# Turning the normalised x of two batches with VectorE and DMA, and a new order of the first batch's loads

## What was changed

Batches 2 and 3 (`TURN = 2` and up) are no longer transposed by TensorE. ScalarE writes xn in another order into `xm`, VectorE transposes it within 32x32 blocks into `xq`, and 16 DMAs of SyncE's queue move the blocks to their places in `xT`. High and low part are then made from `xT` in SBUF, in one instruction each and later in the batch. In the first batch x's first two tiles come as two loads on two queues; the negations of `rou_lo` 2 and 3 go from VectorE to GpSimd; the gathers of the first tile are issued before the load of `down_hi`; `down_lo` comes in two parts. The statistics of batch 1 are all taken ahead of the router's search. In every batch `coefs` of a tile comes behind the first basis product instead of ahead of it. The very last unit works in halves of 256 columns, and the last mixed tile is transposed ahead of the recurrence's projection of that tile instead of behind it.

```diff
+        TURN = 2
+        Q = 32
+        NQB = P // Q
...
+        def move(eng, i, c):
+            eng.dma_start(xT[c * Q:(c + 1) * Q].rearrange("p k (t s) -> p (k t) s", s=P)[:, :, i * Q:(i + 1) * Q],
+                          xq[i * Q:(i + 1) * Q].rearrange("p k t s -> p (k t) s")[:, :, c * Q:(c + 1) * Q]
+                          ).then_inc(xT_loaded, 16)
...
-            sp.dma_start(x_sb[0][:, 0:HT], x_v[0][:, 0:HT]).then_inc(x_half_loaded, 16)
+            sp.dma_start(x_sb[0][:, 0], x_v[0][:, 0]).then_inc(x_tile_loaded[0], 16)
...
             for b in range(NB):
+                if TURN <= b + 1 < NB:
+                    sp.wait_ge(xq_ready, b + 2 - TURN)
+                    for i in range(NQB):
+                        for c in range(NQB):
+                            move(sp, i, c)
...
             for w in range(2, 2 * NU):
-                pool.wait_ge(rouneg2_ready, w - 1)
+                pool.wait_ge(rouhi_loaded[w], 16)
+                nc.gpsimd.tensor_scalar(rou_lo[:, w], rou_hi[:, w].bitcast(fp32), -1.0, 0.0, ALU.mult, ALU.add).then_inc(rouneg2_ready, 1)
+                wait_apart(pool, rouneg2_ready, w - 1)
                 rou_rest(w)
-            nc.gpsimd.dma_start(down_hi[:], down_w).then_inc(downhi_loaded, 16)
             pool.wait_ge(table_stored, 16)
             for b in range(NB):
                 pick(b, 0)
+                if b == 0:
+                    nc.gpsimd.dma_start(down_hi[:], down_w).then_inc(downhi_loaded, 16)
                 pick(b, 1)
                 if b == 0:
-                    pool.wait_ge(downneg_ready, 1)
-                    nc.gpsimd.dma_start(down_lo[:], down_w, accum_op=ALU.add).then_inc(downlo_loaded, 16)
+                    for g in range(2):
+                        pool.wait_ge(downneg_ready, g + 1)
+                        nc.gpsimd.dma_start(down_lo[:, DOWN[g]], down_w[:, DOWN[g]], accum_op=ALU.add).then_inc(downlo_loaded[g], 16)
...
+            sc.dma_start(x_sb[0][:, 1], x_v[0][:, 1]).then_inc(x_tile_loaded[1], 16)
...
+            def high_turned(b):
+                sc.wait_ge(xT_loaded, turned(b))
+                nc.scalar.activation(xT_hi[b % 2][:], xT[:], ACT.Copy).then_inc(xhi_ready, 2)
...
+                    else:
+                        nc.scalar.activation(xm[:, :, j], x_sb[b % 2][:, j].rearrange("p (k s) -> p k s", k=KC), ACT.Identity,
+                                             bias=offset[:, j:j + 1], scale=rstd[:, j:j + 1]).then_inc(xm_ready, 1)
...
                     sc.wait_ge(downhi_loaded, 16)
-                    nc.scalar.activation(down_lo[:], down_hi[:].bitcast(fp32), ACT.Copy, scale=-1.0).then_inc(downneg_ready, 1)
+                    down_negate(0)
                     unit_act(0, 0, 1)
+                    down_negate(1)
...
                 unit_act(b, 3, 0)
                 take_mixedT(b, 2)
-                unit_act(b, 3, 1)
+                if TURN <= b + 1 < NB:
+                    high_turned(b + 1)
                 if b < LAST:
+                    unit_act(b, 3, 1)
                     take_mixedT(b, 3)
                     take_logits(b + 1)
                 else:
+                    half_act(0)
+                    half_act(1)
                     take_mixedT(b, 3)
...
+            def low_turned(b):
+                dve.wait_ge(xhi_ready, 2 * b + 2)
+                nc.vector.tensor_tensor(xT_lo[b % 2][:], xT[:], xT_hi[b % 2][:].bitcast(fp32), ALU.subtract).then_inc(xlo_ready, 2)
+
+            def turn(b):
+                dve.wait_ge(xm_ready, (b - TURN + 1) * NT)
+                nc.vector.transpose(xq[:].rearrange("p k t s -> p (k t s)"), xm[:].rearrange("p k t s -> p (k t s)")).then_inc(xq_ready, 1)
...
             def mix(b, j, u):
                 basis_mul(b, j, u)
+                if u == 0:
+                    coefs(b, j)
...
                 mix(b, 0, 0)
+                if 0 < b < LAST:
+                    turn(b + 1)
                 mix(b, 0, 1)
...
                 mix(b, 3, 0)
                 mixed_low(b, 2)
-                mix(b, 3, 1)
+                if TURN <= b + 1 < NB:
+                    low_turned(b + 1)
+                if b < LAST:
+                    mix(b, 3, 1)
+                else:
+                    half_mix(0)
+                    half_mix(1)
...
             def router(b):
                 for j in range(NT):
-                    if j % HT == 0:
+                    if b < TURN and j % HT == 0:
                         pe.wait_ge(xT_ready, b * 2 + j // HT + 1)
+                    elif b >= TURN and j == 0:
+                        pe.wait_ge(xT_loaded, turned(b))
...
                 elif j == NT - 1:
+                    if b == LAST:
+                        mix_transpose(b, j)
                     pe.wait_ge(act_ready[0], b * NT + NT)
                     pe.wait_ge(basis_ready[0], b * NT + NT)
...
-                if b == LAST and j == NT - 1:
-                    mix_transpose(b, j)
...
-                if b < LAST:
+                if b + 1 < TURN:
                     pe.wait_ge(shaact_ready, b * DC + 2)
                     transposes(b + 1, 0)
                     transposes(b + 1, 1)
...
-                unit(b, 3, 1)
+                if b < LAST:
+                    unit(b, 3, 1)
+                else:
+                    last_unit()
```

More of the change, by code:

```diff
@@ L90, in layer_kernel @@
         xn = sb("xn", [P, NT, H])
+        xm = sb("xm", [P, KC, NT, P])
+        xq = sb("xq", [P, KC, NT, P])
         xT_hi = [sb(f"xT_hi{p}", [P, KC, T], fp32r) for p in range(2)]
@@ L146, in layer_kernel @@
         sums_ps = wide[1]
+        half_gate_ps = [gate_ps[1][:, 0:FW // 2], wide[0][:, 0:FW // 2]]
+        half_up_ps = [up_ps[1][:, 0:FW // 2], wide[1][:, 0:FW // 2]]
+        TURN = 2
+        Q = 32
+        NQB = P // Q
         HALF = T // 2
@@ L150, in layer_kernel @@
         LAST = NB - 1
-        x_half_loaded = sem("x_half_loaded")
+        x_tile_loaded = [sem(f"x_tile_loaded{j}") for j in range(T // P // 2)]
         x_loaded = [sem(f"x_loaded{b}") for b in range(NB)]
@@ L159, in layer_kernel @@
         downhi_loaded = sem("downhi_loaded")
-        downlo_loaded = sem("downlo_loaded")
+        downlo_loaded = [sem(f"downlo_loaded{g}") for g in range(2)]
         small_loaded = [sem(f"small_loaded{w}") for w in range(3)]
@@ L181, in layer_kernel @@
         xt_ready = sem("xt_ready")
+        xm_ready = sem("xm_ready")
+        xq_ready = sem("xq_ready")
+        xT_loaded = sem("xT_loaded")
         xhi_ready = sem("xhi_ready")
@@ L228, in layer_kernel @@
         basis_ready = [sem(f"basis_ready{u}") for u in range(NU)]
+        half_gate_ready = sem("half_gate_ready")
+        half_up_ready = sem("half_up_ready")
+        half_act_ready = sem("half_act_ready")
+        half_basis_ready = sem("half_basis_ready")
         mix_steps = sem("mix_steps")
@@ L236, in layer_kernel @@
         out_stored = [sem(f"out_stored{j}") for j in range(NT)]
+        DOWN = (slice(0, DC), slice(DC, 2 * DC + 1))
         MIX = NK * NT
@@ L246, in layer_kernel @@
         shup_ps = [[aux, proj]] + [[up_ps[1], wide[0]]] * LAST
-        xt_ps = [[aux, proj]] + [wide] * LAST
+        xt_ps = [[aux, proj]] + [wide] * (TURN - 1)
         router_ps = [aux] + [wide[0]] * LAST
@@ L254, in coefs_at, with turned @@
             return NT * b + k
+        def turned(b):
+            return 16 * NQB * NQB * (b - TURN + 1)
         def rstd_at(b, k):
@@ L371, in rou_negate, with down_negate @@
                 nc.scalar.activation(rou_lo[:, w], rou_hi[:, w].bitcast(fp32), ACT.Copy, scale=-1.0).then_inc(rouneg_ready, 1)
+            def down_negate(g):
+                nc.scalar.activation(down_lo[:, DOWN[g]], down_hi[:, DOWN[g]].bitcast(fp32), ACT.Copy,
+                                     scale=-1.0).then_inc(downneg_ready, 1)
             def take_logits(b):
@@ L426, in unit_act, with half_act @@
                 nc.scalar.activation(act[u][:], gate_ps[u][:], ACT.Silu).then_inc(act_ready[u], 1)
+            def half_act(h):
+                sc.wait_ge(half_gate_ready, h + 1)
+                nc.scalar.activation(act[1][:, h * FW // 2:(h + 1) * FW // 2], half_gate_ps[h], ACT.Silu).then_inc(half_act_ready, 1)
             def take_mixedT(b, j):
@@ L434, in normalise @@
                 for j in range(NT):
-                    nc.scalar.activation(xn[:, j], x_sb[b % 2][:, j], ACT.Identity, bias=offset[:, j:j + 1],
-                                         scale=rstd[:, j:j + 1]).then_inc(xn_ready, 1)
+                    if b < TURN:
+                        nc.scalar.activation(xn[:, j], x_sb[b % 2][:, j], ACT.Identity, bias=offset[:, j:j + 1],
+                                             scale=rstd[:, j:j + 1]).then_inc(xn_ready, 1)
+                    else:
+                        nc.scalar.activation(xm[:, :, j], x_sb[b % 2][:, j].rearrange("p (k s) -> p k s", k=KC), ACT.Identity,
```

(64 more changed lines are left out.)

## What the kernel has to compute

```python
xn = layernorm(x)                                        # x: 4 x 512 x 256
# recurrence
i, f, g = xn @ Wi.T, xn @ Wf.T, xn @ Wg.T
gate = sigmoid(f);  v = silu(i) * (1 - gate)
o[t] = gate[t] * o[t-1] + v[t]                           # along the 512 tokens
o = o * rsqrt(mean(o*o) + 1e-5) * gnorm_w * g * sigmoid(g)
rec = o @ Wo.T
# experts: top 4 of 128; an expert is a mix of 8 shared basis slices of 128 channels
probs = softmax(xn @ w_router);  topk_p, topk_idx = top_k(probs, 4)
topk_w = topk_p / (sum(topk_p) + 1e-8)
basis = silu(xn @ w_gate) * (xn @ w_up)                  # tokens x 8 x 128
p = amplitudes[..., 0]**2 + amplitudes[..., 1]**2;  mix = p / (sum(p) + 1e-8)
mixed = einsum('tek,tki->tei', mix[topk_idx], basis)
routed = sum over e of topk_w * expert_scale[topk_idx] * (mixed @ w_down)
shared = (silu(xn @ shared_w_gate) * (xn @ shared_w_up)) @ shared_w_down
out = x + rec + routed + shared
```

## Baseline

| | |
|---|---|
| time, median of 3 runs | 203.32 us |
| time of the profiled execution | 203.32 us |
| its span in the trace | 201.5 us |
| TensorE matmuls busy | 195.5 us (97%) |
| VectorE busy | 161.2 us (80%) |
| ScalarE busy | 103.8 us (52%) |
| GpSimd busy | 87.9 us (44%) |
| granted TensorE clock, mean | 1.0 of full speed |
| TensorE's waits: for the identity at the start | 1.5 us |
| for the first tile's last mixing step | 0.6 us |
| for the experts' low weights | 0.3 us |
| for the first basis of the second tile | 0.3 us |
| for the first rstd | 0.2 us |

### One profiled run, no edit

One profiled execution on the slowest core, in us unless ns is written; L12 is line 12 of the kernel. 1 busy time (PEld: TensorE's weight loads), 2 busy tenths in 40 slices (PEclk: granted clock), 3 DMA queues, 4 the chain that ended last, 5 costly groups with the idle time before them and its releaser, 6 DMA issues.

```text
span 201.5 us, 3153 instructions
## 1 busy us (share of the span) xinstructions
PE 195.5 (97%) x1056; PEld 166.1 (82%) x1056; DVE 161.2 (80%) x452; ACT 103.8 (52%) x211; POOL 87.9 (44%) x94
## 2 busy tenths in 40 slices
PE   6999998999999999999999999999999999999994
PEld 6799875888898888888898888888899888888883
DVE  2898968999787897978777988897688478897774
ACT  2487998443239697125119699214417787121120
POOL 1717878654005887800003788730001787740000
PEclk9999999999999999999999999999999999999999
DMA  3999974401004000000005000000001000000001
GB/s 118 371 408 163 207 203 63 72 12 22 26 29 133 2 2 3 3 29 2 26 0 162 2 3 2 3 1 29 26 3 55 3 2 3 4 1 29 6 21 52
DMA packets 9232, 11.62 MB, mean 58 GB/s; under 512 B 3200, under 2 KB 7424, under 8 KB 9216
## 3 DMA queue, kind: packets, MB, share of 16 engines
q0 software_dynamic: 3488, 5.77, 14.0%
q1 hardware_dynamic: 5152, 5.51, 8.1%
q10 hardware_dynamic: 576, 0.14, 0.3%
HBM read 9.32 MB, written 2.10 MB: 57 GB/s over the span
## 4 chain that ended last, share of the span: by engine, by line
PE 80%; DMA 8%; POOL 5%; DVE 4%; issue 2%; ACT 1%; DVEq 0%; POOLq 0%
PE gate_ps L900 20%; PE up_ps L900 20%; PE wide L819 12%; PE proj L826 10%; PE up_ps L819 4%; PE gate_ps L819 4%; DMA rou_hi<-routed_w 3%; PE wide L842 3%; DMA picked<-mix_table,rank 3%; POOL picked L312 2%; PE up_ps L826 2%; POOL rou_lo L319 2%; DVE mixed L651 2%; DMA x_sb<-x 2%; PE wide L834 1%
## 5 line engine op out<-in xcount | busy, mean ns | idle before, releaser
L312 POOL DMA_INDIRECT picked<-mix_table,rank x64 | 69.4, 1084 | 77.6 <-DVE rank L564 59.5
L426 ACT ACTIVATE act<-gate_ps 128x512 f32<-128x512 f32 x32 | 19.1, 598 | 62.7 <-PE gate_ps L900 62.7
L651 DVE SCALAR_TENSOR_TENSOR mixed<-basis,coef,mixed 128x128 f32<-128x128 f32 x112 | 39.5, 353 | 4.0
L636 DVE TENSOR_TENSOR basis<-act,up_ps 128x512 f32<-128x512 f32 x32 | 21.9, 685 | 13.2 <-ACT act L426 13.2
L900 PE MATMUL gate_ps<-rou_hi,xT_hi 128*128 128x512 f32 x64 | 26.6, 416 | 0.7 <-DMA rou_lo<-routed_w 0.3
L900 PE MATMUL gate_ps<-rou_hi,xT_lo 128*128 128x512 f32 x64 | 25.4, 397 | 0.0
L900 PE MATMUL up_ps<-rou_hi,xT_hi 128*128 128x512 f32 x64 | 25.3, 395 | 0.0
L900 PE MATMUL up_ps<-rou_hi,xT_lo 128*128 128x512 f32 x64 | 25.3, 395 | 0.0
L900 PE MATMUL up_ps<-rou_lo,xT_hi 128*128 128x512 f32 x64 | 25.2, 393 | 0.0
L900 PE MATMUL gate_ps<-rou_lo,xT_hi 128*128 128x512 f32 x64 | 25.1, 392 | 0.0
L900 PEld LDWEIGHTS gate_ps<-rou_hi,xT_hi 128*128 128x128 f32 x64 | 12.0, 188 | 4.0 <-issue 1.5
(11 more groups left out here) (209 smaller groups left out, 467.5 us busy)
## 6 DMA issues: line engine op xcount, KB each, us to landing
rou_hi<-routed_w POOLq DMA_DIRECT2D x4, 512.0 KB, 7.5
rou_lo<-routed_w POOLq DMA_DIRECT2D x4, 512.0 KB, 7.9
out<-out_sb SPq DMA_DIRECT2D x16, 128.0 KB, 1.8
x_sb<-x SPq DMA_DIRECT2D x3, 512.0 KB, 4.3
picked<-mix_table,rank POOLq DMA_INDIRECT x64, 2.4
rec_st<-rec_w SPq DMA_DIRECT2D x3, 256.0 KB, 5.8
down_hi<-down_w POOLq DMA_DIRECT2D x1, 640.0 KB, 11.5
down_lo<-down_w POOLq DMA_DIRECT2D x1, 640.0 KB, 6.2
```

The source lines that it names most:

```text
L312: nc.gpsimd.indirect_dma_start(picked[:, j, e], None, table, bass.IndirectOffsetOnAxis(rank8[:, j, e:e + 1], 0)).then_inc(picked_loaded[j] ...
L426: nc.scalar.activation(act[u][:], gate_ps[u][:], ACT.Silu).then_inc(act_ready[u], 1)
L636: nc.vector.tensor_tensor(basis[u][:], act[u][:], up_ps[u][:], ALU.mult).then_inc(basis_ready[u], 1)
L651: nc.vector.scalar_tensor_tensor(m[:], basis[u][:, k * P:(k + 1) * P], c, m[:], ALU.mult, ALU.add).then_inc(mix_steps, 1)
```

## Timing with the edit

The kernel now needs 1.2% more time.

The changed kernel takes 205.1 us (median of 8 runs) against 203.26 us before (8 runs on the same chip). The ratio is 1.0121 with a 95% interval of [1.0095, 1.0146]. So it is slower, by about 1.8 us. Five of its runs lie from 204.8 to 205.1 us and three from 206.7 to 207.1; the profiled one is a 204.9. The medians differ by 0.9%; the ratio is higher because it takes in the three high runs.

What follows compares the result with a forecast made beforehand. TensorE was taken to set the time, busy for 97% of the span. The terms -1.7 - 0.2 + 0.6 + 0.3 = -1.0 us gave 202.3 us, range 200.4 to 204.6 us.

Steps and rivals of the forecast that it cites:

- I put the sum ... at -0.2 us: First batch: earlier gathers, later start by GpSimd negations, longer ScalarE wait for down_hi, earlier first statistic: together -0.2 us.
- The saved transposes: TensorE, two batches: the transposes that leave it save 0.87 us each, -1.7 us.
- The turn on VectorE and the coefficients behind the basis: First tile's mixing: turn of 1.2 us and later coefficients make TensorE wait some 0.3 us in each of two batches, +0.6.
- the danger named: The 16 block moves outlast some 20 us until xT is wanted; silu, mixing, TensorE stand: 208 us; slower by over 1%: 0.16.
- The end: Tail: mixing about zero; six projection matmuls between transpose and end, about +0.7 us, perhaps half hidden: +0.3.

## Looking back

### Why the prediction was wrong

It said 202.3 us (200.4 to 204.6) and no change beyond 1%; measured were 205.1 us.

**The main cause of the slower time is the first batch's edits.** These are the gathers ahead of down_hi, the negations on GpSimd, x's first tiles in two loads and the statistics of batch 1 ahead of the rank. With all of them undone and the rest of the change kept, the kernel took 202.27 us, 2.8 us less than the change and 0.9 less than before. The prediction gave them -0.2 us. That step failed: "I put the sum ... at -0.2 us; only 0.6 us of TensorE's waiting is to be had there". It saw all three effects (gathers that land earlier, negations that start them later, ScalarE that waits for down_hi) and took a bound on the gain for the whole range. The cost has no such bound. The edits push late what TensorE needs next:

- Two negations on GpSimd, put back alone, cost 1.3 to 1.5 us. GpSimd took 1.37 us for each, VectorE 0.69. They hold back the queue behind them, and rou_lo's last load was issued at 20.35 us instead of 18.06; TensorE waited 1.79 us for it in the profiled run, which took 0.85 us more than the median. And VectorE won nothing: it gave away 1.5 us of negations (0.69 and 0.79 us before), but two decays and negmax took 3.5 us in all where they had taken 1.05, and its rank came at 19.87 us instead of 18.82 before (19.14 with this edit undone too).
- The first tile's gathers ahead of down_hi, put back alone, cost 0.5 us at most, not clear of the spread of the runs: down_hi was issued at 26.20 us instead of 18.23 before, and ScalarE waited 0.3 us for it. With the rest of the change in place it was issued 2 us later still, at 28.30 us, and then ScalarE waited 3.2 us for it and TensorE 3.17 us at its first mixed tile. There the old order alone gave back about 1 us in two of four runs.
- Both together cost 1.9 us, and with x's first load in two 2.3; that last step is not clear of the spread either. The statistics ahead of the rank are the only edit left between that kernel and the change. They cost 0.5 us by the medians and 1.2 by the ratios, which take in the runs near 207 us, and no kernel without them had such runs. The rank came 0.75 us later with them, at 20.79 us instead of 20.04. What they cost on top of the old first batch alone wasn't run.

So no one edit costs it all, and how much each costs depends on the others: all of them lengthen one chain, VectorE's rank, GpSimd's queue, down_hi, down_lo, and TensorE meets it at three places. With the silu taken ahead of the wait for down_hi, TensorE waited 3.1 us for down_lo instead and the kernel took 207.5 us. With TensorE's 3.17 us wait filled by dummy transposes the clock stayed at its full level, TensorE waited 1.3 us for down_lo (in a run of 206.7 us), and the fastest runs took 205.0 to 205.15 us, as in the change. The granted clock fell to its lower level behind the 3.17 us wait, for 1.2 us of TensorE's time; the prediction hadn't foreseen it. It doesn't explain the slower time: four of the five runs near 205 us had a mean granted clock of 1.000.

**The saved transposes: right.** 0.87 us for each of two batches was forecast. TensorE's lag is how much later than in the kernel before it comes to the transpose of a mixed tile. Between the second and the third tile, where the saved transposes stood, it shrank by 0.94 and 0.88 us.

**The turn on VectorE and the coefficients behind the basis: right in kind, too small.** 1.2 us were estimated for the turn and 1.24 measured. The prediction's rows, a mixing that ended at 129.1 us and a TensorE that wanted it at 129.72, give a wait of 0.6 us with such a turn between; it took half of that and gave no reason. VectorE had been idle for 0.60 us just before the second basis product, which the turn can fill. TensorE's recorded waits were 0.19 and 0.18 us, and its lag grew by 0.34 and 0.41 us up to the first transpose of a mixed tile, close to the 0.3. What the prediction left out came later: 0.08 and 0.06 us more at the second tile and 0.15 us in each batch at the fourth. So some 0.6 us, not 0.3, stand against each 0.9 saved.

**The coefficients behind the basis in the first batch: missed, and a gain.** There the basis product had stood behind the gathers. With the first batch's other edits undone it started at 28.88 us instead of 30.90, and TensorE was 0.7 us ahead at the end of that batch. A wait of 0.31 us for the basis product was gone, and one of 0.35 us for rou_lo too, which has nothing to do with the coefficients; what the new place gives by itself wasn't run. So the 0.6 us at the transpose were not all that could be had in that batch either: that wait stayed, and the gain came from these two. In the full change this is eaten up.

**The moves: the danger named didn't come.** The 16 moves were 11.6 us in SyncE's queue (one issue in 0.61 us) and each landed in 1.9 us (3.1 at most), so xT was whole at about 96.5 us (issues from 82.98 to 94.55), and ScalarE, in its own order, came to it at 100.56. The forecast of 208 us had named the wrong transfer: a late one did stop silu, mixing and TensorE, but it was down_hi.

**The end: right.** +0.3 us was forecast for the six matmuls in the way; from the fourth batch's first mixed tile to the end of the span the lag grew from 1.31 to 1.6 us.

So outside the first batch the sum was -0.8 us, and the trace shows -0.3 (-0.6 in the two batches, +0.3 at the end). That the kernel with the first batch's edits undone came out at 202.27 us, the predicted 202.3, is luck: some 0.7 us of its 0.9 are the missed gain of the first batch.

### What to carry to other kernels

A wait of 0.6 us bounds what an edit can win there, not what it can lose: for each transfer that is moved back, look up who needs it next and how long it lay ready, and for each engine that it passes, what stands behind the wait in that engine's order. Here down_hi had landed only 0.3 us before ScalarE wanted it. What counted was the landing, not the issue: issued 8.0 and 10.1 us later, it landed 0.5 and 2.8 us later. And freeing one of the users of the late weights moved the wait to the next, down_lo's. Work isn't free on a second engine either: half as fast here and in the way of the first, it cost the engine that it was to relieve more than it took away.

### What the runs showed of the hardware

**Some of VectorE's instructions stood still while GpSimd negated in SBUF.** With GpSimd's two negations put back alone, 15.85 to 17.22 and 18.40 to 19.77 us, VectorE's negmax of four elements per partition took 1.15 us instead of 0.17 and ended at 19.80, as the negation did; two decays took 2.37 instead of 0.88 us. In the change it was the variance's addition, 1.41 us instead of 0.17. The batch statistics that ran at the same time in the change weren't slowed (1.41 us for four, 0.75 for two before). The Trainium skill, SBUF — State Buffer, "Who interferes with whom", says that the two engines share one pair of ports, that one of them holds it for a whole instruction, and that VectorE's tensor_scalar can, in its two-port modes, be among those that ask for it. The trace agrees: of VectorE's instructions that met a negation, those of tensor_scalar waited until its end, and four MAX8 (0.86 us, 0.85 before) did not.

**The landing of one load differed from run to run.** The 512 KB of batch 1's x landed 8.9 to 11.4 us after their issue in the five profiled kernels whose first load was in one piece, and 10.7 to 14.2 us in the six with it in two, one of them on another queue. Whether the second queue does it, and why, wasn't told apart. It cost time only where the rank stood behind the whole of it.

**The granted clock doesn't follow from the length of a wait alone.** It fell to its lower level behind the 3.17 us wait in the change, and with the negations alone on GpSimd behind one of 1.79 us (0.82 and 0.75 in the two stretches of 4 us from 28 us on). With the gathers first, the negations on GpSimd and x in two loads, TensorE waited 1.79 us just before its first mixed tile, and 1.00 was granted throughout. The change itself had a mean granted clock of 0.991 in one of its five runs near 205 us and 1.000 in four. What tells these apart wasn't tried.
